# Attention layer and mixture of experts in one kernel: the hand-over to the output projection and the tail, with their transfers and low parts on other queues

## The diff under test

- The sums of the last group go out on ScalarE's queue (`stage_sums`); ScalarE takes a Sqrt of a constant ahead of them.
- The shared weights are loaded by GpSimd's queue, after the last pair's spread inverse has arrived.
- On SyncE's queue the spread of the last pair's inverse precedes the loads of the last two chunks of x.
- On VectorE the last pair's reciprocal follows the first row's scale and offset.
- GpSimd divides the first half between the weight loads, the second after `shared_low(0)`; ScalarE's `shared_high` runs at tiles 5 to 12 instead of 1 to 8.
- In the tail VectorE makes the low parts, GpSimd only fetches; the rows weighed beside each unit and the places of the norms of rows 7 to 11 are shifted.

```diff
+    def stage_sums(eng, g):
+        pair, at = g // 2, 64 * (g % 2)
+        for h in range(REP):
+            eng.dma_start(d_x[pair % 2][at + HEAD * h:at + HEAD * (h + 1), :], o_t[g % 2][VW * h + HEAD:VW * h + HEAD + 1, :]
+                          ).then_inc(staged[g % 4], DMA)
...
-            for h in range(REP):
-                sp.dma_start(d_x[pair % 2][at + HEAD * h:at + HEAD * (h + 1), :], o_t[parity][VW * h + HEAD:VW * h + HEAD + 1, :]
-                             ).then_inc(staged[g % 4], DMA)
+            if g < GROUPS - 1:
+                stage_sums(sp, g)
...
             sp.wait_ge(*ended["weighed"])
+            spread_inverse(sp, LAST_PAIR)
             load_x(sp, 2)
             load_x(sp, 3)
-            spread_inverse(sp, LAST_PAIR)
...
+            def load_shared(p):
+                pool.dma_start(gu_raw[p][:], ins["w_gate_up"][p].rearrange("(k p) n -> p k n", p=P)).then_inc(sw_in[p], DMA)
+                pool.dma_start(dn_raw[p][:], ins["w_down"][p]).then_inc(sw_in[p], DMA)
...
+            pool.wait_ge(*ended["weighed"])
+            pool.wait_ge(inverse_in, (LAST_PAIR + 1) * DMA)
+            load_shared(0)
+            load_shared(1)
+            divide_last(0)
+            load_shared(2)
+            pool.wait_ge(*ended["divided"])
+            load_shared(3)
             shared_low(0)
+            divide_last(1)
             shared_low(1)
-            divide_last(0)
-            divide_last(1)
             shared_low(2)
             shared_low(3)
...
-            for u in range(HALF_CHUNKS * SHARED, CHUNKS * SHARED):
-                act_low(u)
-                if u == HALF_CHUNKS * SHARED:
-                    for j in range(DEPTH):
-                        pool.wait_ge(stored[j], len(range(j, SLOT_TILES, DEPTH)) * DMA)
-                for n in range((u - HALF_CHUNKS * SHARED) * 5, min((u - HALF_CHUNKS * SHARED) * 5 + 5, 2 * T)):
-                    fetch(n)
+            for j in range(DEPTH):
+                pool.wait_ge(stored[j], len(range(j, SLOT_TILES, DEPTH)) * DMA)
+            for n in range(2 * T):
+                fetch(n)
...
-            act.wait_ge(*ended["weighed"])
-            act.wait_ge(*ended["divided"])
-            for p in range(SHARED):
-                load_shared(p)
+            nc.scalar.activation(spread[:, T - 1:T], eps[:, 0:1], ACT.Sqrt)
+
+            act.wait_ge(*ended["copied"])
+            stage_sums(act, GROUPS - 1)
...
-                if 1 <= t <= 2 * SHARED:
-                    shared_high((t - 1) // 2, (t - 1) % 2)
+                if 5 <= t < 5 + 2 * SHARED:
+                    shared_high((t - 5) // 2, (t - 5) % 2)
...
                 silu(u)
+                if u == late + 7:
+                    for t in range(FIRST_ROWS, 10):
+                        norm(t, T + 2)
                 act_to_high(u)
...
-            root_some(FIRST_ROWS, 12, T + 12)
-            for t in range(FIRST_ROWS, 12):
+                    root_some(FIRST_ROWS, 12, T + 12)
+            for t in range(10, 12):
                 norm(t, T + 2)
...
+                if t >= 2:
+                    turned_to_low(t - 2)
+                scale_and_offset(t, t + 1, t + 1)
                 if t == 0:
                     for g in (GROUPS - 2, GROUPS - 1):
                         dve.wait_ge(staged[g % 4], GROUPS // 4 * 2 * REP * DMA)
                     nc.vector.reciprocal(d_x[LAST_PAIR % 2][:], d_x[LAST_PAIR % 2][:]).then_inc(inverted, 1)
-                if t >= 2:
-                    turned_to_low(t - 2)
-                scale_and_offset(t, t + 1, t + 1)
...
-            WEIGHED_BESIDE = [(), (0, 1), (2, 3), (4, 5, 6), (7,), (8, 9, 10), (11, 12, 13), (14, 15)]
+            WEIGHED_BESIDE = [(), (0, 1), (2, 3, 4), (5, 6), (7, 8), (9, 10, 11), (12, 13, 14), (15,)]
+
+            def late_act_low(u):
+                _, act, high, low = acts_of(u)
+
+                dve.wait_ge(act_high, u + 1)
+                tt(low[u % 2][:], act[:], high[u % 2][:], ALU.subtract).then_inc(act_split, 1)
+
             for u in range(late, CHUNKS * SHARED):
+                mine = WEIGHED_BESIDE[u - late]
                 product(u)
                 if u == late + 4:
                     add_shared(2)
                     dve.wait_ge(summed, 3 * TILES)
-                if u == late + 5:
+                elif u == late + 5:
                     scale_and_offset(0, FIRST_ROWS, T + 1)
-                mine = WEIGHED_BESIDE[u - late]
-                for t in mine:
+                    weigh_in(mine[0])
+                elif mine and u < late + 7:
+                    weigh_in(mine[0])
+                late_act_low(u)
+                for t in mine[0 if u in (late + 4, late + 7) else 1:]:
                     weigh_in(t)
                 for t in mine:
                     if t < 12:
                         average(t, T + t + 1)
-            scale_and_offset(FIRST_ROWS, 12, T + 2)
+                if u == late + 6:
+                    scale_and_offset(FIRST_ROWS, 12, T + 2)
```

More of the change, by code:

```diff
@@ L879, in attend @@
     ended = dict(weighed=(weighed, GROUPS * len(SEGS)), copied=(out_copied, 2 * GROUPS), divided=(a_made, PIECES * LAST_PAIR))
-    return dict(sync=sync, scalar=scalar, gpsimd=gpsimd, vector=vector, tensor=tensor), ended, first, first_loaded, load_x, spread_inverse
+    return dict(sync=sync, scalar=scalar, gpsimd=gpsimd, vector=vector, tensor=tensor), ended, first, first_loaded, load_x, spread_inverse, stage_sums
 def transform(nc, ins, out, x_s, y_s, ident, small, place, a_hi, a_lo, wo_hi, wo_lo, w_gate, fold, eps, rows, o_c, d_c, d_x, staged,
-              inverted, inverse_in, x_in, attention, ended, load_x, spread_inverse):
+              inverted, inverse_in, x_in, attention, ended, load_x, spread_inverse, stage_sums):
     with ExitStack() as c:
@@ L1172, in act_to_high @@
                 nc.scalar.activation(acts_of(u)[2][u % 2][:], acts_of(u)[1][:], ACT.Copy).then_inc(act_high, 1)
-            def load_shared(p):
-                act.dma_start(gu_raw[p][:], ins["w_gate_up"][p].rearrange("(k p) n -> p k n", p=P)).then_inc(sw_in[p], DMA)
-                act.dma_start(dn_raw[p][:], ins["w_down"][p]).then_inc(sw_in[p], DMA)
             def store_result(tile):
@@ L1771, in layer @@
         inverted, inverse_out, inverse_in = [c.enter_context(nc.semaphore(n)) for n in ("inverted", "inverse_out", "inverse_in")]
-        attention, ended, first, first_loaded, load_x, spread_inverse = attend(
+        attention, ended, first, first_loaded, load_x, spread_inverse, stage_sums = attend(
             nc, c, ins, q_s, k_s, m_s, r_s, values, ident, place, a_hi, a_lo, wo_hi, wo_lo, w_gate, fold, eps, rows, o_c, d_c,
@@ L1805, in layer @@
         transform(nc, ins, out, x_s, y_s, ident, small, place, a_hi, a_lo, wo_hi, wo_lo, w_gate, fold, eps, rows, o_c, d_c, d_x, staged,
-                  inverted, inverse_in, x_in, attention_and_before, ended, load_x, spread_inverse)
+                  inverted, inverse_in, x_in, attention_and_before, ended, load_x, spread_inverse, stage_sums)
 def arrange(a):
```

## The program it belongs to

```python
# x: (2, 1024, 512); 32 query heads, 8 key heads, head 16; 16 experts, 2 per token
h   = layernorm(x + attention(x) @ Wo)              # causal softmax, rotary
g,u = split(h @ shared_gate_up.T); shared = (silu(g) * u) @ shared_down.T
p   = top2(softmax(h @ gate_w.T)), scaled to sum 1
moe = sum_e p[e] * (silu(h @ G[e].T) * (h @ U[e].T)) @ D[e].T
out = layernorm(h + moe + shared)
```

## Where the time went without the edit

| what | value |
|---|---|
| median of 3 runs | 752.13 us (752.11 to 752.72) |
| profiled execution | 753.53 us |
| its span | 751.8 us |
| TensorE matmuls busy | 703.4 us, 94% of the span |
| VectorE busy | 420.6 us, 56% |
| ScalarE busy | 435.3 us, 58% |
| GpSimd busy | 172.7 us, 23% |
| the stretch 387 to 392 us | TensorE busy 0.11 us |

### Profiler output for the unedited kernel

The page is one execution under the profiler, slowest core; times in us unless marked ns, Lnnn a source line. Parts: engine busy times, 40 slices in busy tenths (PEclk is TensorE's granted clock), DMA queues, the critical chain, the costliest instruction groups (busy, mean ns, idle before and its releaser), DMA issues.

```text
span 751.8 us, 12188 instructions
## 1 busy us (share of the span) xinstructions
PE 703.4 (94%) x4348; PEld 440.5 (59%) x4348; DVE 420.6 (56%) x762; ACT 435.3 (58%) x593; POOL 172.7 (23%) x170
## 2 busy tenths in 40 slices
PE   4999949999999999999979999998999999999993
PEld 3666723333333333333358888887777777778882
DVE  2678885555646464654647643582333333444996
ACT  3444449999999999999926543111222222331245
POOL 0435015000000000000007402134333332206881
PEclk9999959999999999999999999999999999999997
DMA  8144777466657575755384225109955555424674
GB/s 309 60 137 148 188 210 209 85 98 106 108 88 121 103 122 84 138 101 93 101 249 132 85 83 170 41 1 329 378 167 164 166 169 158 151 85 116 169 236 165
DMA packets 58284, 109.46 MB, mean 146 GB/s; under 512 B 11568, under 2 KB 23472, under 8 KB 58224
## 3 DMA queue, kind: packets, MB, share of 16 engines
q1 hardware_dynamic: 40864, 70.90, 38.2%
q0 software_dynamic: 6320, 20.71, 9.7%
q10 hardware_dynamic: 11040, 17.04, 6.3%
HBM read 72.19 MB, written 31.98 MB: 139 GB/s over the span
## 4 chain that ended last, share of the span: by engine, by line
PE 56%; issue 12%; ACT 9%; DVE 7%; DMA 7%; POOL 6%; SPq 2%; ACTq 0%; DVEq 0%; POOLq 0%
PE out_ps L852 12%; PE ring L835 10%; PE bank L1670 10%; ACT prob L727 6%; PE bank L1541 5%; PE bank L1501 5%; PE bank L1680 5%; POOL y_g L1085 4%; PE bank L1586 3%; PE bank L1651 2%; DVE prod L263 2%; DMA w<-in_w_qkv 2%; DMA q_st<-m_scratch 2%; DVE rot L272 1%; DVE prob L815 1%
## 5 line engine op out<-in xcount | busy, mean ns | idle before, releaser
L727 ACT ACTIVATE prob<-ring 128x1024 f32<-128x1024 f32 (+1 forms) x320 | 266.6, 1028 | 3.6 <-PE ring L835 3.6
L852 PE MATMUL out_ps<-prob,v_st 128*32 128x512 f32 (+3 forms) x1536 | 158.6, 500 | 2.4 <-DVE prob L815 1.2
L835 PEld LDWEIGHTS ring<-q_st,k_st 64*128 64x128 f32 x768 | 66.5, 187 | 135.2 <-ACT prob L727 91.9
L835 PE MATMUL ring<-q_st,k_st 64*128 64x512 f32 (+3 forms) x768 | 131.1, 412 | 7.5 <-DMA q_st<-m_scratch 3.8
L815 DVE TENSOR_TENSOR prob<-prob,cap 128x256 f32<-128x256 f32 (+1 forms) x192 | 99.9, 539 | 67.5 <-ACT prob L727 65.9
L1670 PE MATMUL bank<-w_all,x_t 128*128 x376 | 91.6, 386 | 0.1
L1670 PEld LDWEIGHTS bank<-w_all,x_t 128*128 128x128 f32 x376 | 67.7, 190 | 9.2 <-issue 0.3
L1232 ACT ACTIVATE gate<-bank 128x128 f32<-128x128 f32 x47 | 13.0, 277 | 102.0 <-PE bank L1670 102.0
L1079 POOL DMA_INDIRECT x_g<-x_scratch,table x47 | 44.5, 946 | 97.3 <-PE bank L1651 95.6
L852 PEld LDWEIGHTS out_ps<-prob,v_st 128*32 128x32 f32 x1536 | 33.6, 108 | 42.5 <-issue 28.9
L1430 DVE TENSOR_TENSOR acts<-bank,gate 128x128 f32<-128x128 f32 x47 | 13.7, 292 | 77.6 <-ACT gate L1232 77.6
(11 more groups left out here) (218 smaller groups left out, 1116.4 us busy)
## 6 DMA issues: line engine op xcount, KB each, us to landing
y_scratch<-y ACTq DMA_DIRECT2D x47, 256.0 KB, 2.5
q_scratch<-parts SPq DMA_DIRECT2D x32, 256.0 KB, 3.3
q_st<-q_scratch SPq DMA_DIRECT2D x32, 256.0 KB
w_all<-in_w_gate_up SPq DMA_DIRECT2D x16, 512.0 KB, 8.9
k_st<-k_scratch SPq DMA_DIRECT2D x96, 64.0 KB
q_st<-q_scratch SPq DMA_DIRECT2D x32, 128.0 KB
rows<-in_x SPq DMA_DIRECT2D x4, 1024.0 KB, 9.1
o_c<-o_t SPq DMA_DIRECT2D x64, 64.0 KB, 3.9
```

Of the source, the lines that this page charges most:

```text
L727: nc.scalar.activation(prob_view(kt, j, a, b), score_view(ring[n % 3], kt, half, j), ACT.Exp, scale=SCALE).then_inc(expd, 1)
L835: last = nc.tensor.matmul(view[:, 2 * z + jj if j is None else z, :], k_st[parity][rows, kt * P:(kt + 1) * P], q_st[parity][rows, jj, a:b] ...
L852: last = nc.tensor.matmul(out_ps[VW * h:VW * (h + 1), a:b], v_st[g % 2][:, kt, :], prob_of(kt)[:, h, a - first_of(kt):b - first_of(kt)], s ...
```

## Measured

The edit saved 0.59% of the run time.

| | before | after |
|---|---|---|
| median | 752.33 us (15 runs, 751.18 to 754.72) | 748.09 us (15 runs, 746.09 to 751.09) |
| profiled execution, its span | 753.53, 751.8 us | 748.63, 746.9 us |
| end of attention (first projection matmul) to the first matmul of unit 0 | 65.53 us | 62.11 us |
| from there to the first matmul of the up half of unit 8 | 232.09 us | 231.40 us |
| from there to the end | 75.41 us | 73.93 us |

The ratio after to before is 0.9941, 95% interval 0.9930 to 0.9953: 4.2 us faster. The prediction had 742.8 us. In the two traces the hand-over and projection give 3.4 us, the middle 0.7, the tail 1.5; attention ended 0.7 us later in the trace of after, so the spans differ by 4.9. The profiled execution of before took 1.2 us more than its median, so differences against that one trace come out somewhat large.

What follows compares the result with a forecast made beforehand. The prediction took TensorE to bound both places, the hand-over from attention to the output projection and the shared expert's last eight units: 752.1 - 7.9 + 1.5 - 2.9 = 742.8 us, with 8 chances in 10 between 739.8 and 747.0.

Steps and rivals of the forecast that it cites:

- what would come back after the hand-over: Projection: 1.5 us of new TensorE idle time, from tile 8's division behind GpSimd's transfers and ScalarE meeting late weights at tile 5.
- the two gains: Time taken off at the hand-over from attention to the output projection, 7.9 us, and in the shared expert's last eight units, 2.9.
- The wait at the hand-over would go: Attention to output projection: TensorE's 4.9 us idle goes, plus 0.7 on slow transposes and 2.3 on slow matmuls, 7.9 us.
- four steps at once: Hand-over: row's scale first, Sqrt table loaded early, sums on another queue, other loads held back; together 7.9 us.
- the weights loaded about 16 us later: Projection: shared weights load about 16 us later, so ScalarE meets them in its queue at tile 5; part of the 1.5 us.
- The division would be short of time at tile 8: Projection: tile 8, 8 us sooner, needs three 1.30 us GpSimd operations behind four transfers; part of the 1.5 us.
- The tail would give 2.9 us: Shared expert's last eight units: 1.1 us from the low part moved to VectorE plus 1.8 from norms moved ahead.
- 1.1 us for the low part: Tail: TensorE's 1.1 us wait for a low part from GpSimd goes when VectorE makes it.
- 1.8 us for the four last rows: Tail: five norms in one 3.63 us ScalarE block hold up the last four rows; moving three ahead gives 1.8 us.
- the eight subtractions: Tail: VectorE gains eight subtractions of about 0.7 us, which its idle time should take.
- the earlier end of the fetches: Tail: the fetches end about ten microseconds earlier.
- The loss case: ScalarE stalls at tile 5 and each later weight, 8 us; overfull VectorE holds TensorE in the tail, 4; 753 us, slower 0.02.

## Looking back

### Why the prediction was wrong

The direction was right and the time was not: 742.8 us was forecast, within 739.8 to 747.0, and 748.1 measured. The change gave 4.2 us, where the range allowed no less than 5.1 (752.1 - 747.0). The main cause is one term, what would come back after the hand-over: it was taken as 1.5 us and was 4.2 by the medians, 4.4 in the traces. ScalarE, in whose queue the work of every tile stands, waited 3.47 us for the first shared weight, and that wait spread to TensorE. With 2.7 us less there the kernel would have taken 745.4 us (an estimate: 748.1 - 2.7), inside the range; the two gains, both forecast too large, account for the rest.

- **The wait at the hand-over would go, 7.9 us.** The wait went; the size holds for the one trace that it was read from. With the whole change made and the high parts of the shared weights two tiles later, the stretch from the end of attention to the shared expert took 57.74 us against 65.53 in that trace, and no wait of TensorE is left in it. But a second trace with the old hand-over, of the kernel with the tail's part of the change alone, has 63.90 us, with 4.4 us of idle time and faster matmuls behind it: 6.2 us. The medians of the same two kernels, 750.38 and 743.91 us, give 6.5. The forecast also gave the credit to four steps at once. Two of them turned out to be worth nothing singly: with the reciprocal put ahead of the first row's scale again the kernel took 743.25 us, with the sums back on SyncE's queue 743.87, against 743.91. The profile shows what is common to all three: the small loads of the sums landed 2.4 us after issue (1.7 on SyncE's queue) where they had taken about 6 beside x and the weights. How much of the gain is due to the holding back of the loads, and how much to the early Sqrt, no run separates. On the queues, the Trainium skill's page "DMA: Bandwidth & Descriptors", section "Issuing engines are not separate DMA queues", says that issuing from several engines saves only the time that a sequencer takes to initiate the transfers. These runs agree: the four sums were issued about 2.4 us sooner from ScalarE, and the time did not change.
- **1.5 us would come back.** This is the step that failed. ScalarE did meet the weights at tile 5, as foreseen, but they came at 404.33 us, 3.47 us after it was free. The price is not that wait but what it set off. TensorE idled 0.9 us at the transposes of tile 6; ScalarE, behind by its queue and with a weight's high part in every tile, stayed late until the logits, where TensorE idled 1.5 us; and then its matmuls were slow: the fold took 1.14 instead of 0.80 us, and the next twelve matmuls, which ran mostly at a granted clock of 0.50, 4.37 instead of 2.87. 0.9 + 1.5 + 0.3 + 1.5 = 4.2 us; the stretch with the high parts at tile 7 is shorter by 62.11 - 57.74 = 4.4, and the medians differ by 748.09 - 743.91 = 4.2 us. This shows the cause: the two kernels differ in the place of those eight copies alone. And with the weights loaded early from ScalarE's queue the copies stood at tiles 5 to 12 as before, and neither ScalarE waited for a weight nor TensorE for the transposes of tile 6 or the logits: it is the landing of the weights against the place in the queue, not the place alone.
- **Why that was not foreseen.** The forecast had the weights loaded about 16 us later, and that was right: counted from the end of attention their first load was issued at 0.0 us before and at 16.3 after. What it did not add up was when they land and when ScalarE asks. In the kernel before, the second of the first weight's two loads was issued at 379.2 us, such a load took 8.5 us to land (median), and ScalarE was done with the norm of tile 5 at 408.1 us. Moved by the forecast's own 16 and 7.9 us, the landing comes at 395.2 + 8.5 = 403.7 and the request at 400.2 us: an estimate of 3.5 us of waiting, from rows that were at hand, against 3.47 measured. The 1.5 us stood without a sum.
- **Why the weights were that late.** The longest piece ahead of them is the inverse's spread, 8.11 us for 512 KB, and it was not mainly x that made it slow: with x held back until the inverse had landed it still took 6.70 us, the weights then took 9.28 us beside more of x instead of 7.66, ScalarE still waited 3.7 us, and the kernel took 748.31 us. The Trainium skill's page "DMA: Bandwidth & Descriptors", section "Anatomy of one DMA — SWDGE (gpsimd) path", gives 2.0 us plus bytes over 436e3 per us for a transfer issued by GpSimd; for 512 KB that would be an estimate of 3.2 us. This transfer is issued by SyncE and reads each of its eight rows sixteen times, and took twice that; the measurement decides.
- **The division would be short of time at tile 8.** It was in time, by 1.5 us: GpSimd had finished the first half by 402.6 us, and tile 8 began at 404.1. Only with the weights back on ScalarE's queue did it hold TensorE up, for 1.3 us, in a kernel of 746.80 us.
- **The tail would give 2.9 us.** It gave 1.5 in the traces, and the tail's part of the change alone 1.8 by the medians (0.6 to 2.3). Of the 1.1 us for the low part 0.5 came: 1.1 was the wait of the weight load, while the matmuls idled only 0.65 us before and 0.18 after. What is left comes from three norms moved ahead on ScalarE, which run for 2.21 us just before the high part of unit 15; VectorE's low part waits 1.42 us for it. Of the 1.8 us for the four last rows 0.9 came: from the first of their sums to the end of the last norm it is 10.4 us before and 9.4 after, as VectorE adds and averages them one behind the other, at 1.8 us a row (three of the four sums start 1.81 and 1.84 us apart). That VectorE's idle time would take the eight subtractions was right, and so was the earlier end of the fetches: the last was issued 28.4 instead of 19.0 us before the end.
- **The loss case.** It named the right place, ScalarE standing at tile 5, but as the whole gain lost and again at each later weight. Only the first weight was late.

By the medians the change splits into 6.5 us gained at the hand-over, 1.8 in the tail and 4.2 lost in the projection: 6.5 + 1.8 - 4.2 = 4.1, with 4.2 measured, where the forecast had 7.9 + 2.9 - 1.5 = 9.3. The 0.7 us that the middle gave in the traces need not come from the change: among the changed kernel and its variants, whose code there is the same, that stretch took 231.3 to 231.95 us, against 232.09 before. What stays open: the runs of the changed kernel lie wider (746.1 to 751.1 us) than those with the high parts at tile 7 (742.4 to 744.3), which would fit a wait that hangs on when a transfer lands, but no trace of a slower run was at hand to show it.

### What to carry to other kernels

When a load is held back to clear the way for a more urgent one, add up the whole row of transfers ahead of it, each with its own latency, and compare the landing with the moment at which an in-order queue first asks for it; then move the first use behind that, which here cost one line and gave 4.2 us more. A stall of an engine that feeds TensorE can cost TensorE more than its own length, here 4.2 to 4.4 us for 3.5: as idle time at once, as idle time again while the queue works off its backlog, and as slow matmuls when the clock falls. Read a wait from more than one trace before pricing it: the old one at the hand-over was worth 6.2 us in one and 7.8 in another. Of several steps that clear one wait, undo each singly: here neither of the two tried was needed by itself.

### What the runs showed of the hardware

- The broadcast of the inverse, 32 KB in DRAM to 512 KB in SBUF, took 6.70 us with no other load of the kernel issued beside it and 8.11 us with 2 MB of x behind it. Alone it did not fill the DMA engines: in its last 5.3 us they were busy for a share of 0.40 at 99 GB/s, against 1.0 and 360 GB/s when the weights and x followed.
- The store of the inverse, 32 KB, took 1.44 us alone and 5.54 us beside the weights, 3.8 times as long; the spread of 512 KB slowed only from 6.70 to 8.11 us beside x.
- TensorE's granted clock stayed at 1.00 after an idle time of 0.9 us and fell to 0.50 (1.2 GHz) just after a second one of 1.5 us, 7 us later. In the kernel with the weights on ScalarE's queue it stayed at 1.00 after idle times of 1.6 and 1.3 us, 18 us apart; in the kernel before it was 0.50 after one idle time of 4.9 us.
